# Column strips of 32 in place of 64 for the products of four convolution sweeps

### Which function is being tuned?

```python
def _conv1d(x, w):       # w: (128, 128, 9), padding 4
    return jax.lax.conv_general_dilated(x, w, window_strides=(1,), padding=((4, 4),), ...)

def _propagate(x, w, axis, reverse):
    xm = jnp.moveaxis(x, axis, 0)
    if reverse: xm = xm[::-1]
    def step(prev, cur):
        new = cur + jax.nn.relu(_conv1d(prev, w))
        return (new, new)
    _, outs = jax.lax.scan(step, xm[0], xm[1:])
    ...

x = x + _L0_conv_ref(_gn(x), ...)                      # attention, x is (104, 128, 16, 16)
x = x + _L1_conv_ref(_gn(x), w_down, w_up, w_right, w_left)   # 4 sweeps of 15 steps
```

### What was edited?

The width of a strip.

`STRIP`, the step of the loop in `strips`, is halved. Each product of a sweep becomes four calls of `mm` on 32 columns of the weight, into 32 partitions of the result each, in place of two on 64. Nothing else uses `STRIP`.

```diff
 SUMS_WAIT_AT = 3
-STRIP = 64
+STRIP = 32
 PAIRS = TAPS // 2
```

### What does the profiler show before the change?

The page is one execution under the profiler, slowest core; times in us unless marked ns, Lnnn a source line. Parts: engine busy times, 40 slices in busy tenths (PEclk is TensorE's granted clock), DMA queues, the critical chain, the costliest instruction groups (busy, mean ns, idle before and its releaser), DMA issues.

```text
span 429.9 us, 12880 instructions; the slowest of 8 cores (424.6 to 429.9 us)
## 1 busy us (share of the span) xinstructions
PE 400.8 (93%) x5418; PEld 307.2 (71%) x5418; DVE 302.7 (70%) x856; ACT 149.5 (35%) x302; POOL 193.4 (45%) x160
## 2 busy tenths in 40 slices
PE   8865969999999999999999998799899989999997
PEld 3653846676766666766666554698799989998996
DVE  3975653878977877787898655566766667676765
ACT  1850343665665665656545575400000000000000
POOL 8300062786778988958959521011411111113432
PEclk9985685999999999999999999999999999999999
DMA  7799791431431421311300000300000000000112
GB/s 191 207 248 228 212 219 48 124 88 39 124 96 32 124 62 39 100 61 42 98 2 2 2 3 21 146 3 4 2 4 4 3 3 4 3 3 2 43 43 82
DMA packets 16122, 29.64 MB, mean 69 GB/s; under 512 B 2064, under 2 KB 11488, under 8 KB 15936
## 3 DMA queue, kind: packets, MB, share of 16 engines
q1 hardware_dynamic: 15648, 28.71, 23.8%
q10 hardware_dynamic: 416, 0.11, 0.1%
HBM read 18.35 MB, written 10.35 MB: 67 GB/s over the span
## 4 chain that ended last, share of the span: by engine, by line
PE 82%; DVE 6%; DMA 5%; ACT 2%; issue 2%; SPq 2%; ACTq 1%; DVEq 0%
PE ps_m L884 15%; PE ps_t L1060 13%; PE ps_o L975 13%; PE ps_m L1060 11%; PE ps_t L957 10%; PE ps_o L1060 9%; PE ps_o L909 3%; DMA kstack<-parts_of_k_and_q 2%; DMA parts_of_k_and_q<-parts 2%; ACT state L645 1%; DVE stats L711 1%; DMA cst<-small_dram 1%; PE ps_k L1021 1%; PE ps_k L1006 1%; PE ps_o L991 1%
## 5 line engine op out<-in xcount | busy, mean ns | idle before, releaser
L717 DVE TENSOR_REDUCE row_max<-ps_m 128x1 f32<-128x512 f32 x208 | 125.5, 637 | 53.0 <-PE ps_m L884 52.6
L601 ACT ACTIVATE probs<-ps_t 128x512 f32<-128x512 f32 x177 | 96.2, 594 | 58.3 <-PE ps_t L957 55.3
L469 POOL TENSOR_TENSOR sums<-probs 128x1024 f32<-128x1024 f32 x26 | 61.7, 2373 | 83.8 <-ACT probs L601 83.7
L884 PEld LDWEIGHTS ps_m<-kstack,qstack 96*128 96x128 f32 x384 | 59.8, 202 | 54.1 <-DVE row_max L717 27.0
L884 PE MATMUL ps_m<-kstack,qstack 96*128 96x256 f32 x384 | 87.6, 339 | 11.3 <-issue 8.5
L469 POOL TENSOR_TENSOR sums<-sums,probs 128x1024 f32<-128x1024 f32 x36 | 85.6, 2378 | 13.0 <-ACT probs L601 8.8
L975 PE MATMUL ps_o<-probs,v 128*32 128x256 f32 x768 | 62.6, 398 | 0.1
L560 POOL COPY state<-before 128x104 f32<-128x104 f32 x44 | 12.1, 274 | 111.3 <-DVE before L848 111.3
L957 PE MATMUL ps_t<-qstack,kstack 98*128 98x256 f32 x354 | 58.3, 286 | 0.0
L957 PEld LDWEIGHTS ps_t<-qstack,kstack 98*128 98x128 f32 x354 | 49.4, 192 | 1.0 <-ACT probs L601 0.6
L1060 PE MATMUL ps_o<-before,w_pairs 128*64 128x91 f32 x960 | 47.8, 241 | 0.0
(11 more groups left out here) (131 smaller groups left out, 436.4 us busy)
## 6 DMA issues: line engine op xcount, KB each, us to landing
parts_of_k_and_q<-parts SPq DMA_DIRECT2D x33, 256.0 KB, 3.5
kstack<-parts_of_k_and_q SPq DMA_DIRECT2D x20, 256.0 KB, 4.2
qstack<-parts_of_k_and_q SPq DMA_DIRECT2D x13, 256.0 KB, 4.0
kstack<-parts_of_k_and_q SPq DMA_DIRECT2D x20, 128.0 KB, 4.0
x_all<-x_dram SPq DMA_DIRECT2D x4, 512.0 KB, 8.5
w_later<-sweep_dram SPq DMA_DIRECT2D x1, 1728.0 KB, 7.0
qstack<-parts_of_k_and_q SPq DMA_DIRECT2D x13, 128.0 KB, 3.0
out_dram<-out_cols SPq DMA_DIRECT2D x3, 416.0 KB, 2.4
```

The lines of the kernel that those rows point to most:

```text
L469: engine.tensor_tensor(sums[:, place, :], first, probs[:, tile % P_RING, :], ALU.add).then_inc(s_add[adder], 1)
L601: nc.scalar.activation(probs[:, n % P_RING, 512 * half:512 * half + 512], score_bank(2 * n + half)[0][:, :], ACT.Exp, scale=SCALE).then_in ...
L717: vec.tensor_reduce(row_max[:, p % 2, w, half:half + 1], ps_m[m % M_RING][:, 0:n * L], AX.X, ALU.max).then_inc(s_mr, 1)
L884: last = mm(ps_m[m % M_RING][:, L * k:L * k + L], qstack[0:PARTS, p % Q_RING, h, 128 * qt:128 * qt + 128], kstack[0:PARTS, PLACE[j], h, :] ...
```

### How fast was the old version?

| | before |
|---|---|
| median of 3 runs | 434.98 us (432.12 to 450.84) |
| the profiled execution | 431.71 us |
| its span, slowest core (core 1) | 429.9 us |
| spans of the 8 cores | 424.6 to 429.9 us |
| granted TensorE clock of the cores | 0.960 to 0.972 |
| PE, matmul, busy | 400.8 us (93%), x5418 |
| PEld, weight load, busy | 307.2 us (71%), x5418 |
| DVE, VectorE, busy | 302.7 us (70%), x856 |
| DMA packets, MB | 16122, 29.64 |
| queue of instructions, packets, MB | 42, 0.69 |

### What was expected?

VectorE's chain with the odds' products was taken to bound each 2.50 us step, so doubled TensorE instructions would cost nothing and shorter loads save 1.5 to 3 us: 433 us, no change, between 428 and 459 us.

### What happened to the run time?

The edit cost 8.2% of the run time.

The changed kernel takes 469.87 us (median of 4 runs, 468.99 to 470.40) against 435.31 us before: a ratio of 1.082, 95% interval 1.076 to 1.088. The change costs about 35 us. The forecast was 433 us, no change.

What follows compares the result with a forecast made beforehand.

Steps and rivals of the forecast that it cites:

- VectorE's chain closes the step: Sweep step near 340 us: the chain of releases closes in 2.50 us; TensorE's odds' products are only 0.92 us of it.
- four strips halve what each instruction may take: TensorE in the sweeps: from 40 ns to about 20 ns for each load, with streaming then as long as before.
- neither loads nor issue hold the change back: TensorE's bursts: the attention's 32-wide loads already start 7 ns apart, so no loss in a burst of eight.
- a burst of eight pairs: The attention's strips of 32: eight loads of 109 ns within 0.16 us; no row showed more at the quick rate.
- Late instructions: TensorE in the sweeps: instructions arriving late as well would make "half again" possible, beyond the slower case of 459 us.
- a shorter first load saves 1.5 us: Start of odds' products, once a step: load 109 ns against 134 ns, 0.025 us x 60 less, perhaps 3 us.
- The way to the other side, 459 us: TensorE's sequencer can't sustain bursts of 32 and 40 pairs: 26 ns a pair, step at least 0.4 us longer; slower 0.34.

### Why was the prediction wrong?

It forecast 433 us and no change; with strips of 32 for all sweeps the kernel took 469.87 us against 435.31, 8.2% more.

The main cause: TensorE runs out of instructions. They reach it in blocks of 256 (16 KB), and a new block started every 3.5 us in the median and never within 3.2 us. A step before needed 112 loads and matmuls in 2.50 us, a block in 5.7 us. The changed kernel needs 224, a block in 2.9 us. So TensorE stands still after nearly each block, mostly 0.5 to 1.5 us. On one core the stops that lie 256 instructions apart add up to 35.8 us, the kernel before has none of them, and the span grew by 36.7 us. The clock is not it: 0.963 to 0.970 of full speed on the cores, against 0.960 to 0.972 before.

What ties the loss to the number of instructions and not to the width are the kernels between. A pair is one weight load with its matmul, two instructions; each ratio is to the kernel before as it ran beside it:

| kernel | pairs a step | 256 instructions at 2.50 us a step | us | ratio |
|---|---|---|---|---|
| before | 56 | 5.7 us | 435.31 | 1 |
| odds' products alone on 32 | 72 | 4.4 us | 438.63 | 1.008 |
| strips of 32, three of four made, so a quarter of the products left out | 84 | 3.8 us | 433.79 | 1.0005 |
| evens and odds on 32 | 92 | 3.5 us | 438.94 | 1.010 |
| also three of five of the sums | 104 | 3.1 us | 457.58 | 1.054 |
| all on 32 | 112 | 2.9 us | 469.87 | 1.082 |

The bend lies where a block is used up as fast as one can come. Above it each step takes about as long as its instructions need to arrive: 224 x 3.5 / 256 is 3.06 us, 0.56 us x 60 is 34 us, where 35 were measured. At the bend, with evens and odds on 32, a few short stops are there, 1.8 to 4.7 us in all on a core and 2.9 us in the mean, and make the larger part of that kernel's 1%. The 0.8% of the kernel with the odds alone on 32 have another cause: it has no stops, but its step is 2.57 us in place of 2.50, mainly because the odds' burst started 0.11 us after VectorE's new odds, against 0.06 us, where the width changed from 64 to 32.

The Trainium skill, page "Runtime: NRT & Kernel Launch", section "Instruction fetch mechanics", says that an engine's instructions are refilled in blocks of 16 KiB, 256 instructions, by a queue that the sequencer drives itself; the trace agrees, with stops 256 instructions apart. It also says that "The cost of crossing a 16 KiB boundary is one DMA tail-bump, mostly hidden". Before the change that held, with no stop at a block's end. In the changed kernel it doesn't: there the measured stops at nearly every boundary decide.

Point by point:

- That VectorE's chain closes the step and TensorE's odds' products are 0.92 us of it. This held where instructions were there: 0.90 us for the burst, 1.04 us from its start to `even_sum` after, 1.03 us before. And with a quarter of TensorE's products left out the step was hardly shorter, 2.49 us.
- That four strips halve what each instruction may take and streaming takes as long as before. This held as long as instructions were there: steps of the changed kernel into which no stop fell took 2.51 to 2.56 us with all their 112 pairs, against 2.50 us before.
- That neither loads nor issue hold the change back. This was concluded from a burst of eight pairs and carried over to the whole step, and it is the step that failed. Bursts of 32 and 40 pairs did run at the quick rate, but 112 pairs in every step didn't: an average over several steps has a limit of its own, which no burst shows. Late instructions were named in one sentence as possible, and the sum had no term for them. The term is 35 us. The kernel before showed where to look: its queue of instructions moved 42 packets, a block lasted 5.7 us in the sweeps, and its packets came 4.9 us and more apart. Doubled instructions ask for a block in 2.9 us. A packet takes 0.9 to 1.4 us, and how long its whole round takes was not known. That was the term to price.
- That a shorter first load saves 1.5 us. Nothing of it is seen: all narrow and unhindered, with three of four strips made, the kernel was at 1.0005 (0.998 to 1.003), and `even_sum` started 1.02 us after the burst, against 1.03 us.
- The way to the other side, 459 us, looked at the supply of TensorE, but had the wrong form: not each pair slowed to 26 ns, a figure that came from no row, but bursts with a pair every 17 to 19 ns and a stop after each block.

What stays open: what makes the round of 3.5 us. On one core of the changed kernel, in the median, a packet takes 0.9 us, TensorE resumes 1.4 us after its end, and the next packet starts 1.1 us after that, which is 3.4 us together. So it looks as if one block is asked for only when TensorE has begun the one before. This is a reading of times; no run here changed any of the three parts.

### What carries over to other kernels?

Before a change that multiplies small instructions, count an engine's instructions for each microsecond, not only its busy time: here TensorE was fed 256 in 3.5 us, 73 for each us, and the time rose once a step asked for more (104 pairs in 2.50 us, 83 for each us, cost 5%), though every burst ran at full speed. Two instructions for each load and matmul pair count, and a float32 product makes two pairs. Stops that the profile puts down to "issue", a wait for nothing that it shows, and that return after the same number of instructions are the sign of it; look then at the packets of the instruction queue in the DMA view.

### What did the runs show of the hardware that was not expected?

- The supply of instructions: packets of 16 KB never less than 3.2 us apart in the sweeps of any of the seven kernels, the DMA engines being 2% busy, and TensorE resuming about 1.4 us after a packet's end.
- With each matmul cut in two over the moving columns, pairs with weights 64 wide, on two strips in turn, started one in 29 ns. Loads 32 wide on four strips started one in 17 to 19 ns in runs of 40 and 32 ((0.78 - 0.11) / 39 and (0.69 - 0.11) / 31).
- A switch of width within a step delays TensorE. From strips of 32 to strips of 64 the first wide matmul came 0.83 us after the start of the burst before it, against 0.74 us without a switch; from 64 to 32 the first narrow one came 0.11 us after the result that it waits for, against 0.06 us. Only the second lay on the loop that closes a step.
